# Row-by-row DMA transfers on the scalar and sync queues for part of an indirect gather in a two-layer graph kernel

### What is the reference?

```python
def _rgcn_layer(x, src, dst, edge_type, W, Wl):
    n = x.shape[0]
    r = W.shape[0]
    xw = jnp.einsum('nd,rdh->rnh', x, W)
    msg = xw[edge_type, src]
    key = dst.astype(jnp.int32) * r + edge_type
    cnt = jax.ops.segment_sum(jnp.ones(key.shape, x.dtype), key, num_segments=n * r)
    norm = 1.0 / jnp.maximum(cnt[key], 1.0)
    agg = jax.ops.segment_sum(msg * norm[:, None], dst, num_segments=n)
    out = agg + x @ Wl
    return jax.nn.relu(out)

h = relu-layer(relu-layer(x)); x = layernorm(x + h)
# then, with edges (src, dst):
scores = leaky_relu(alpha_src[src] + alpha_dst[dst], 0.2)
att = exp(clip(scores, -2, 2)); att_norm = att / segment_sum(att, src)[src]
out = segment_sum(h[dst] * att_norm[:, :, None], src); merged = leaky_relu(out.reshape(N, -1) @ merge_kernel, 0.2)
x = layernorm(x + merged)
```

### What does the change do?

In layer 1, 32 of the 1616 tiles and in layer 2, 48, the last ones of each layer, are no longer gathered by GpSimd. Each of their rows is fetched by a DMA of its own, of 256 bytes, whose source address comes from a register that is loaded with the row's index. ScalarE's queue fetches 8 tiles of layer 1 (1024 transfers) and 28 of layer 2 (3584), SyncE's 24 tiles of layer 1 (3072) and 20 of layer 2 (2560). SyncE issues its transfers between its counts of landed tiles, from tile 128 on until 64 tiles before the last of GpSimd's; its counts are now unrolled instead of looped. ScalarE issues its own once its earlier work of the layer is done. The rows land in free SBUF behind the ring, so that they need not wait for a slot, and their tiles are counted in `tiles_in` after all of GpSimd's: first SyncE's, once all of those have landed, then ScalarE's. Two steps on VectorE write the new slots into the plan.

```diff
--- before.py
+++ after.py
@@ -51,10 +51,14 @@
 NK1 = 208
 NI1 = GB * NK1
 PIECES = NI1 // 4
+ACT_TILES = (8, 28)
+SP_TILES = (24, 20)
+POOL_TILES = [NT1 - ACT_TILES[l] - SP_TILES[l] for l in range(2)]
+ROW_SLOTS = NT1 - min(POOL_TILES)
 EPS = 1e-5
 assert 2 * TH * TC == (R + 1) * D and NB % 2 and NK % GU == 0 and NT % WIN == 0
 assert NI >= -(-E // P) + NW - 1 and NT >= NI - NW + 1
-assert NT1 % U == 0 and NT1 >= -(-E // P) and NI1 == NT1 + NB - 1 and NI1 == CB
+assert NT1 % U == 0 and all(n % U == 0 for n in POOL_TILES) and NT1 >= -(-E // P) and NI1 == NT1 + NB - 1 and NI1 == CB
 
 
 def passes(eng, n):
@@ -121,7 +125,8 @@
 
         cst = sb("cst", [P, C_T], F32)
         xh = sb("xh", [P, 2 * NB * D], F32)
-        x2w = sb("x2w", [P, NB * RW], F32)
+        both_rings = sb("rings", [P, RB * RW + NB * RW], F32)
+        ring, x2w = both_rings[:, 0:RB * RW], both_rings[:, RB * RW:(RB + NB) * RW]
         rowplan = sb("rowplan", [P, NI + 256], I32)
         wbuf = sb("wbuf", [P, (R + 1) * D], F32)
         xr = sb("xr", [P, P], F32)
@@ -130,7 +135,6 @@
         smalli = sb("smalli", [P, 4, NB + 1], I32)
         tick = sb("tick", [1, 4], F32)
         stat = sb("stat", [P, 4, 2 * NG], F32)
-        ring = sb("ring", [P, RB * RW], F32)
         ohr = sb("ohr", [P, U, P], F32)
         wm = sb("wm", [P, 4, D], F32)
         wa = sb("wa", [D, 2 * H], F32)
@@ -335,7 +339,33 @@
         slot = [sem(f"slot_dma{k}") for k in range(U)]
         weighed = [sem(f"groups_weighed{l}") for l in range(2)]
         groups_summed = [sem(f"groups_summed{l}") for l in range(2)]
-        GATHERED = [l * (NT1 // U) for l in range(3)]
+        GATHERED = [0, POOL_TILES[0] // U, sum(POOL_TILES) // U]
+        act_rows = [sem(f"act_rows{k}") for k in range(8)]
+        sp_rows = [sem(f"sp_rows{k}") for k in range(8)]
+        HAND_TILES = NT1 - ROW_SLOTS
+
+        def slot_of(t):
+            return t % RB * D if t < HAND_TILES else RB * RW + (t - HAND_TILES) * D
+
+        def fetch_row(eng, l, p, first, n, rows, k, landed):
+            at = slot_of(first + k)
+            eng.dma_start(both_rings[p:p + 1, at:at + D], table[bass.ds(rows[k], 1), :]).then_inc(landed[k % 8], 16)
+
+        def rows_of(eng, p, first, n):
+            return nc.values_load_multi_w_load_instructions(
+                idx1[p:p + 1, first:first + n], engines=[eng.engine], min_val=0, max_val=NB * P * R - 1,
+                skip_runtime_bounds_check_because="source below N times R plus kind below R + 1, as the sort has packed them")[1]
+
+        def fetch_rows(act, l):
+            first, n = NT1 - ACT_TILES[l], ACT_TILES[l]
+            for p in range(P):
+                rows = rows_of(act, p, first, n)
+                for k in range(n):
+                    fetch_row(act, l, p, first, n, rows, k, act_rows)
+
+        def rows_landed(sp, l, tiles, landed):
+            for k in range(8):
+                sp.wait_ge(landed[k], 16 * P * sum(len(range(k, tiles[j], 8)) for j in range(l + 1)))
 
 
         rows_in = sem("rows_in")
@@ -506,7 +536,7 @@
             return BEFORE + m + m // 2
 
         def gather_messages(pool, l):
-            for n in range(NT1 // GB):
+            for n in range(POOL_TILES[l] // GB):
 
                 wait(pool, tiles_in[l], (n + 1) * GB - U)
                 if n == RB // GB:
@@ -515,11 +545,11 @@
                     need = nc.values_load_multi_w_load_instructions(
                         at_need1[0:1, n - RB // GB:n - RB // GB + 1], engines=[pool.engine], min_val=1, max_val=NK1)[1]
                     pool.wait_ge(groups_summed[l], need[0])
-                wait(pool, pool_ticks, l * (NT1 // GB) + n)
+                wait(pool, pool_ticks, l * (POOL_TILES[0] // GB) + n)
                 nc.gpsimd.tensor_tensor(tick[:, 0:1], tick[:, 1:2], tick[:, 2:3], ALU.add).then_inc(pool_ticks, 1)
                 for t in range(n * GB, n * GB + GB):
                     nc.gpsimd.indirect_dma_start(
-                        ring[:, t % RB * D:t % RB * D + D], None, table, bass.IndirectOffsetOnAxis(ap=idx1[:, t:t + 1], axis=0),
+                        both_rings[:, slot_of(t):slot_of(t) + D], None, table, bass.IndirectOffsetOnAxis(ap=idx1[:, t:t + 1], axis=0),
                     ).then_inc(slot[t % U], 16)
 
         def confirm_tiles(sp, l, n):
@@ -528,6 +558,29 @@
                 for k in range(U):
 
                     sp.wait_ge(slot[k], i * 16 + 16 * (GATHERED[l] + 1)).then_inc(tiles_in[l], 1)
+
+        def confirm_and_fetch(sp, l):
+            first, n, begin = POOL_TILES[l], SP_TILES[l], 128
+            todo = [(p, k) for p in range(P) for k in range(n)]
+            done = 0
+            for t in range(POOL_TILES[l]):
+                sp.wait_ge(slot[t % U], 16 * (t // U + GATHERED[l] + 1)).then_inc(tiles_in[l], 1)
+                if t == begin:
+                    sp.wait_ge(piece_plan_ready, 1)
+                    wait_table(sp, l)
+                while done < len(todo) and t >= begin and done * (POOL_TILES[l] - 64 - begin) < len(todo) * (t - begin):
+                    p, k = todo[done]
+                    if k == 0:
+                        rows = rows_of(sp, p, first, n)
+                    fetch_row(sp, l, p, first, n, rows, k, sp_rows)
+                    done += 1
+            assert done == len(todo)
+            rows_landed(sp, l, SP_TILES, sp_rows)
+            for _ in range(n):
+                sp.wait_ge(slot[0], 16).then_inc(tiles_in[l], 1)
+            rows_landed(sp, l, ACT_TILES, act_rows)
+            for _ in range(ACT_TILES[l]):
+                sp.wait_ge(slot[0], 16).then_inc(tiles_in[l], 1)
 
         def weigh_group(dve, l, j, h):
             wait(dve, groups_summed[l], j - 1)
@@ -538,13 +591,13 @@
 
         def sum_group(pe, l, j, h):
             bins = batch_values(pe, at_bin1, j, (NB - 1) * D)
-            slots = batch_values(pe, at_slot1, j, (RB - 1) * D)
+            slots = batch_values(pe, at_slot1, j, slot_of(NT1 - 1))
             landed = nc.values_load_multi_w_load_instructions(
                 at_landed1[0:1, bass.ds(j, 1)], engines=[pe.engine], min_val=1, max_val=NT1)[1]
             wait(pe, weighed[l], j + 1)
             pe.wait_ge(tiles_in[l], landed[0])
             for k in range(GB):
-                ins = pe.matmul(ps[:, bass.ds(bins[k], D)], ohr[:, h * GB + k, :], ring[:, bass.ds(slots[k], D)],
+                ins = pe.matmul(ps[:, bass.ds(bins[k], D)], ohr[:, h * GB + k, :], both_rings[:, bass.ds(slots[k], D)],
                                 start=False, stop=False, skip_group_check=True)
             ins.then_inc(groups_summed[l], 1)
 
@@ -626,11 +679,11 @@
             for q in range(2):
                 sp.dma_start(w4[q][:, 0:R, :], W2.rearrange("r d h -> d r h")).then_inc(weights2_loaded, 16)
                 sp.dma_start(w4[q][:, R, :], Wl2).then_inc(weights2_loaded, 16)
-            confirm_tiles(sp, 0, NT1)
+            confirm_and_fetch(sp, 0)
             sp.wait_ge(groups_summed[0], NK1)
             sp.dma_start(step_no, consts[:, C_T:C_T + NI]).then_inc(steps_loaded, 16)
             store_table(sp, 1)
-            confirm_tiles(sp, 1, NT1)
+            confirm_and_fetch(sp, 1)
 
             sp.wait_ge(alpha_copied, 2)
             sp.dma_start(node_rows.rearrange("(p b) f -> p b f", b=NB), x2).then_inc(node_rows_stored, 16)
@@ -975,7 +1028,15 @@
                 link(V.scalar_tensor_tensor(tiles, tile_no[:, cols], 1.0, counted(c), ALU.add, ALU.subtract))
                 V.tensor_scalar(piece_bin[c % 2], counted(c), float(P), None, ALU.mult)
                 V.tensor_scalar(at_bin1[:, cols], counted(c)[0:1, :], float(D), -float(D), ALU.mult, ALU.add)
-                V.tensor_scalar(at_slot1[:, cols], tiles[64:65, :], RB - 1, 6, ALU.bitwise_and, ALU.logical_shift_left)
+                link(V.tensor_scalar(at_slot1[:, cols], tiles[64:65, :], RB - 1, 6, ALU.bitwise_and, ALU.logical_shift_left))
+                if c == 3:
+                    late = small.rearrange("p k b -> p (k b)")[64:65, 0:PIECES]
+                    for n in sorted({HAND_TILES, up(HAND_TILES, RB)}):
+                        if n < NT1:
+                            dve.wait_ge(v, links[0])
+                            link(V.tensor_scalar(late, tiles[64:65, :], n - 0.5,
+                                                 float(RB * D if n > HAND_TILES else slot_of(n) - n % RB * D), ALU.is_ge, ALU.mult))
+                            link(V.tensor_tensor(at_slot1[:, cols], at_slot1[:, cols], late, ALU.add))
                 V.tensor_scalar(at_landed1[:, c * PIECES // GB:(c + 1) * PIECES // GB], tiles[64:65, GB - 1:PIECES:GB], 1.0, None, ALU.add)
                 for h in holding1(c):
                     wait(dve, piece_choice_used, made - 3)
@@ -1282,6 +1343,9 @@
                 take_blocks(act, m, 1)
             act.wait_ge(first_nodes_ready, 2)
             act.dma_start(first_nodes.rearrange("a (q h) -> q (a h)", q=P), first_ends).then_inc(first_nodes_stored, 16)
```

(7 more changed lines are left out.)

### Where does the old version spend its time?

The page is one execution under the profiler, slowest core; times in us unless marked ns, Lnnn a source line. Parts: engine busy times, 40 slices in busy tenths (PEclk is TensorE's granted clock), DMA queues, the critical chain, the costliest instruction groups (busy, mean ns, idle before and its releaser), DMA issues.

```text
span 7301.9 us, 90292 instructions
## 1 busy us (share of the span) xinstructions
PE 3635.5 (50%) x18699; PEld 3125.8 (43%) x18700; DVE 3276.1 (45%) x10468; ACT 896.8 (12%) x2064; POOL 4878.0 (67%) x5477
## 2 busy tenths in 40 slices
PE   7763444434333359433333333334656555556555
PEld 4433333333333345333333333334555555555555
DVE  7995444555322224322222222223666666666665
ACT  5540000000000026100000000000111111111113
POOL 0018777777777740577777777776777777777770
PEclk8775555555555569655555555555555555555556
DMA  7451111111111139311111111113111111111121
GB/s 251 193 194 31 24 25 25 25 24 25 25 26 26 26 126 376 118 26 26 26 26 26 26 26 26 26 26 41 31 31 30 30 31 31 31 31 30 29 29 12
DMA packets 227457, 399.58 MB, mean 55 GB/s; under 512 B 120991, under 2 KB 122733, under 8 KB 201892
## 3 DMA queue, kind: packets, MB, share of 16 engines
q0 software_dynamic: 155648, 167.22, 13.0%
q1 hardware_dynamic: 70056, 224.30, 8.3%
q10 hardware_dynamic: 1404, 4.57, 0.2%
HBM read 183.24 MB, written 212.52 MB: 54 GB/s over the span
## 4 chain that ended last, share of the span: by engine, by line
POOL 41%; issue 20%; DMA 17%; DVE 10%; PE 7%; DVEq 3%; POOLq 2%; SPq 1%; ACT 0%; ACTq 0%
POOL ring L521 31%; DMA ring<-message_table,arena 12%; POOL ring L1530 10%; PE ps L429 4%; DMA ring<-node_rows,wbuf 4%; DVE arena L1197 2%; DVE arena L714 2%; DVE arena L715 2%; POOLq L515 1%; DVEq L573 1%; DVE ohr L1169 1%; DVE wbuf L1184 1%; DVEq L1174 1%; PE ps L1503 1%; DVEq L1197 1%
## 5 line engine op out<-in xcount | busy, mean ns | idle before, releaser
L521 POOL DMA_INDIRECT ring<-message_table,arena x3232 | 3177.2, 983 | 923.1 <-issue 765.4
L547 PE MATMUL ps<-ring,ohr 128*128 x6656 | 1526.9, 424 | 2550.1 <-SPq L530 2542.9
L547 PEld LDWEIGHTS ps<-ring,ohr 128*128 128x128 f32 x6656 | 1451.0, 331 | 2633.8 <-issue 2633.7
L535 DVE TENSOR_SCALAR ohr<-cst,arena 128x128 f32<-128x128 f32 x3328 | 901.6, 367 | 2836.8 <-PE ps L547 2836.5
L1530 POOL DMA_INDIRECT ring<-node_rows,wbuf x1632 | 1544.7, 946 | 465.8 <-issue 385.8
L1475 PE MATMUL ps<-ring,ohr 128*128 x4032 | 925.3, 421 | 80.2 <-DVE ohr L1169 80.2
L1475 PEld LDWEIGHTS ps<-ring,ohr 128*128 128x128 f32 x4032 | 879.1, 331 | 149.3 <-issue 149.3
L1197 DVE TENSOR_TENSOR arena<-arena,ps 128x65 f32 x2016 | 449.8, 223 | 507.3 <-issue 236.2
L1466 PE MATMUL ps<-identb,wbuf 128*16 128x128 bf16 x2016 | 257.1, 309 | 772.0 <-DVE wbuf L1161 772.0
L519 POOL TENSOR_TENSOR tick<-tick 1x1 f32<-1x1 f32 x404 | 96.6, 239 | 809.8 <-DMA message_table<-arena 802.8
L429 PE MATMUL ps<-wbuf,xrT 64*128 64x352 f32 x2352 | 557.9, 547 | 9.4 <-ACT arena L389 8.7
(11 more groups left out here) (232 smaller groups left out, 1772.4 us busy)
## 6 DMA issues: line engine op xcount, KB each, us to landing
message_table<-arena SPq DMA_DIRECT2D x58, 1056.0 KB, 4.6
message_table<-arena SPq DMA_DIRECT2D x58, 1024.0 KB, 4.6
ring<-message_table,arena POOLq DMA_INDIRECT x3232, 2.4
message_table<-x2w SPq DMA_DIRECT2D x40, 1056.0 KB, 4.7
ring<-node_rows,wbuf POOLq DMA_INDIRECT x1632, 2.5
message_table<-ohr SPq DMA_DIRECT2D x24, 1024.0 KB, 5.3
message_table<-x2w SPq DMA_DIRECT2D x16, 1024.0 KB, 3.9
wbuf<-in_L_gnn_W SPq DMA_DIRECT2D x4, 1040.0 KB, 10.3
```

The source lines that it names most:

```text
L521: nc.gpsimd.indirect_dma_start(ring[:, t % RB * D:t % RB * D + D], None, table, bass.IndirectOffsetOnAxis(ap=idx1[:, t:t + 1], axis=0),).t ...
L535: ins = nc.vector.tensor_scalar(ohr[:, h * GB + k, :], iota, rel[:, bass.ds(j * GB + k, 1)], weight[:, bass.ds(j * GB + k, 1)], ALU.is_equ ...
L547: ins = pe.matmul(ps[:, bass.ds(bins[k], D)], ohr[:, h * GB + k, :], ring[:, bass.ds(slots[k], D)], start=False, stop=False, skip_group_ch ...
```

### How long did it take before?

| | us |
|---|---|
| time, median of 3 runs | 7295.26 |
| the profiled execution's own time | 7303.75 |
| its span | 7301.9 |
| POOL busy in the span | 4878.0 (67%) |
| L521, gather of the two layers: busy / idle before it | 3177.2 / 923.1 (x3232) |
| L1530, gather of the attention stage: busy / idle before it | 1544.7 / 465.8 (x1632) |
| L547, matmuls of the groups: busy / idle before them | 1526.9 / 2550.1 (x6656) |

### Faster or slower?

The kernel now needs 0.87% less time.

The changed kernel takes 7231.76 us (median of 4 runs, 7229.28 to 7237.34) against 7295.46 us (median of 4, 7289.98 to 7298.4) for the kernel before on the same chip. The ratio is 0.9913, with a 95% interval of 0.9901 to 0.9925, which is 64 us. The profiled execution took 7232.49 us and its span is 7230.7 us.

The account below looks back on a forecast made before the run. GpSimd's gather rate was taken to bound both relational layers; 40 and 61 us saved less 17 and 25 us coming back gave 101 - 42 = 59 us, so 7236 us, range 7195 to 7330.

Parts of the forecast that it names:

- What bounds the kernel: Both relational layers: GpSimd's gather rate bounds, 1.34 and 1.26 us per tile; at 1.26 us each, 40 and 61 us leave.
- What comes back: End of each layer: 4 and 6 groups summed after the count, 3.67 us matmuls plus 0.5 us handover each, 17 and 25 us.
- Do the queues keep pace: SyncE's and ScalarE's queues, both layers: a row with register loads costs near 0.45 to 0.5 us, so transfers fit, narrowly.
- The way to the other side: Both queues: at 0.70 us a row counts come late, GpSimd waits, total about 8050 us; chance of slower 0.26.
- the 300 us named for layer 1: Layer 1: at 0.70 us a row SyncE needs 2150 us, GpSimd waits for late counts, the layer grows some 300 us.
- The sum: Whole kernel: 101 us of gathers saved less 42 us coming back, 59 us saved if the two queues keep pace.

### Why was the prediction right?

The prediction was 7236 us with a range of 7195 to 7330; 7231.76 us was measured. The main cause: 80 of GpSimd's 3232 gathers left the path, which made the gathering 102.0 us shorter, and their rows came in time on two queues that had room for them. Some 35 us came back at the ends of the two layers.

**What bounds the kernel.** It held GpSimd's rate of gathers for the bound, 1.34 us a tile in layer 1 and 1.26 us in layer 2, by the distance between the first and the last gather and by TensorE's waits. That held: the rate stayed at 1.340 and 1.262 us, and layer 1 lost 40.9 us and layer 2 61.1 us of gathering, where 40 and 61 were forecast. The prediction took 1.26 us for the moved tiles of layer 1 as well, without saying why. It came out because layer 1's 1.34 us is an average over a slower first part: its last 336 gathers are 1.26 us apart in the kernel before. With 1.34 us the term would have been 43 us. With rows in layer 1 only, the kernel was 28 us faster than before, and layer 2 took 2047.0 us against 2047.7 us before, so each layer's part stands by itself.

**What comes back.** It expected 17 and 25 us, because the moved tiles are counted last, so that their 4 and 6 groups follow GpSimd's last gather. Measured were 12.0 us in layer 1 (the stretch from the last gather to the last group grew from 7.6 to 19.6 us) and 23.1 us in layer 2 (from 7.6 to 30.7). When as many tiles went by rows, but tiles that are counted 48 (layer 1) or 32 (layer 2) of GpSimd's tiles before the end, the stretches fell to 7.9 and 7.8 us and the time to 7196.9 us, 35 us below the changed kernel. With all row transfers left out, the stretch of layer 2 was still 30.5 us. That shows that the order of the counts is all of it. The size for layer 1 was too high, 17 us where 12.0 were measured. The sum gave every group 0.5 us between its matmuls and the next one's, and in layer 1 there is no gap: the group that was last before and the four behind it ran in one piece of 17.89 us, 3.58 us each, which is 14.2 us more than the one group of before. And the piece started 1.7 us after the last gather, where the last group of before started 3.9 us after it, another 2.2 us. In layer 2 seven groups, the last one of before and six more, took 28.6 us, 4.1 us each, with 0.3 to 0.7 us between them. The kernel has TensorE's groups of layer 1 unrolled and those of layer 2 in a loop of two groups a pass. That would explain the gaps, but no run tested it.

**Do the queues keep pace.** It put a row at 0.45 to 0.5 us and expected the queues to fit narrowly. The price was right for three of the four parts: ScalarE's 3584 rows of layer 2 took 1718 us, 0.48 us each, and SyncE's 0.49 us; ScalarE's rows in layer 1, 8 to a partition, took 549 us for 1024, 0.54 us. It was an estimate between two other kinds of transfer, 0.36 us for one and 0.68 us for one of 16 of many short pieces, so that it came out is in part luck. "Narrowly" was too careful: ScalarE ended 219 us (layer 1) and 259 us (layer 2) before GpSimd, and SyncE still waited 265 and 411 us for gathers within the stretches of its transfers. With all 10240 transfers left out the kernel took 7234.84 us, so queues that keep pace cost nothing that can be measured. The register loads were in the prediction's price but not as a term of their own, and they are the part that moves.

**What makes up a row.** A partition's 28 rows took 13.4 us on ScalarE's queue: a load of 28 registers at 2.05 us, and 0.41 us for each row, of which the DMA instruction is 0.235 us. With 8 rows the load is 0.84 us. The price of a row was 0.54 us where one load served 8 rows and 0.48 us where it served 28. That is no rule for all sizes: with two loads of 18 registers to a partition it was 0.58 us. The Trainium skill, page "DMA: Bandwidth & Descriptors", section "Latency and other measured facts", puts the floor of a `tensor_load` at about 600 ns; the trace agrees, its shortest being 738 ns, for 8 registers.

**The way to the other side.** It named a price of 0.70 us, at which the counts come late, GpSimd waits for them and some 800 us are added. With 8 tiles of layer 2 moved from SyncE's to ScalarE's queue, and the registers loaded in two batches of 18, a row came to 0.58 us, the rows ended at 5613 us instead of 4652, and the kernel took 7926.84 us (one run). So the danger was real and near: 1024 rows more and 0.1 us more for each turned 64 us of gain into over 600 us of loss. The wait was another than the one named: GpSimd gathered on as before, and TensorE waited 678 us for the last rows behind it. What late counts of SyncE would do to GpSimd, the 300 us named for layer 1, no run shows.

**The sum.** Forecast were 101 - 42 = 59 us. By the profiles it is 102.0 - 35.1 = 66.9 us, and by the medians 64 us; the profiles' first 6.2 us, ahead of the first gather, are taken for scatter. The forecast of 59 us was low by 5 us at the end of layer 1, 2 us at the end of layer 2 and 1 us in the gathers. What stays open is why the second of the two loads of 18 registers takes over 4 us.

### What carries over to other kernels?

Where one engine's issue rate bounds a gather, part of the rows can be moved to idle DMA queues, and the gain is the moved tiles times that engine's time per tile, read where the moved tiles lie and not as the average of the stage. Count on two prices: the queue's rows must all be in before the bounding engine's last tile, since any overrun is paid in full, and what is consumed only after that tile adds its own time at the end. Let the moved part be consumed a few groups before the end, and the second price goes (35 us here). Price the register loads by themselves, in the batches that will be used.

### What did the runs show of the hardware that was not expected?

- A register load on ScalarE's queue took 0.84 us for 8 registers and 2.05 us for 28, about 0.06 us for a register more; in batches of 18 the first load of a partition took about 1.8 us and the second about 4.3 us.
- Over 10,000 transfers of 256 bytes on two queues beside GpSimd's gathers left the gathers' rate as it was, 1.340 against 1.339 us a tile in layer 1 and 1.262 us in layer 2 both times.
- A transfer of one row with its source in a register held ScalarE's queue for 0.235 us and SyncE's for 0.225 us; the stores of the table, of 1024 or 1056 KB each, held SyncE's queue for 0.32 us (before the change) and 0.33 us (after it).
